# Attention outputs of twelve heads packed by transfers for one projection, and an image of the keys and queries written in two parts, in an attention and feed-forward block on eight cores

## Chip, cores and metric

One Trainium2 chip, eight cores, one launch. Each core computes one sequence of the batch (512 tokens, 128 channels) by the same program and exchanges nothing with the others. The metric is the device time in microseconds of the slowest core.

## What is computed

```python
x = x + attention(layernorm(x))      # 16 heads of 8 channels, a bias by relative position, softmax
x = x + rwkv_ffn(layernorm(x))       # mixes each token with the token before it

def attention(x):                    # (8, 512, 128)
    q, k, v = x @ wq.T + bq, x @ wk.T + bk, x @ wv.T + bv
    attn = softmax(q k^T / sqrt(8) + rel_bias[bucket(j - i)])
    return (attn @ v) @ wo.T + bo

def rwkv_ffn(x):
    xr, xk = mu_r * x + (1 - mu_r) * x_prev, mu_k * x + (1 - mu_k) * x_prev
    return sigmoid(xr @ W_r.T) * (relu(xk @ W_k.T) ** 2 @ W_v.T)
```

## The kernel before

The program of a core is written out by hand, one instruction stream for each engine, tied by semaphores. An engine works its stream strictly in order, and so does SP (SyncE), which issues nearly all transfers: a wait in it holds back every transfer that stands behind it.

**Attention by pairs of heads.** The 16 heads form eight pairs (0 to 7). q and k are each split in three bf16 parts (high, mid, low, in the tile `parts`: 128 channels, q or k, part, 512 tokens), and the scores of one head are one product over 48 rows, six slots for each of its 8 channels, which pair the parts. The stacked operands are `k_stack` (96 rows of two heads, one for each pair) and `q_stack` (one for each head). For pairs 0 and 1 TensorE builds them with selection matrices (`select_k`, `select_q`). For pairs 2 to 7 SP writes the parts into DRAM, in `image[1]` (k) and `image[0]` (q), each row repeated in the slots that want it (`write_image`, three transfers each, L447), and reads them back as stacks (`load_stacks`, L452 and L455). It writes channels 32 to 127 at once: 288, 192 and 96 KB for k and the same for q.

**Bias.** `bias_tab` holds a Toeplitz table of the bias for each head, partly filled by GpSimd and ScalarE, partly loaded from a line in DRAM (`load_tab`, L431, 128 KB for a pair). `band_tab` holds it as three bf16 parts for the second pass (`load_band`, L437), 60 KB three times for heads 0 to 3, 180 KB three times for heads 4 to 15.

**Ticks.** TensorE goes through ticks t (the loop around L700). In tick t it makes the scores of maximum tile t (`max_scores`, L554): 64 tiles, eight for each pair (`TILES`), so pair 2 begins at tile 16, pair 3 at 24, pair 4 at 32. VectorE adds the bias to a tile and takes the maxima of its rows (`maximum`, L1020); it waits for the pair's table (`tab_loaded`) at its first tile. TensorE waits for the pair's stacks (`stacks_loaded`) there, and for the two score banks, so it runs at most two tiles ahead of VectorE. GpSimd splits the eight maxima into two bf16 parts (`split_shift`). They become rows of `q_stack`, for pairs 2 to 6 by a transpose in tick 8(p+1)+2, a copy by ScalarE (L809) and a transfer of 4 KB (`load_shift`, L460), for the others directly. Then TensorE makes the scores again in the other orientation (`exp_scores`, L607, and the band of the bias, L614), 32 units of 128 keys and two heads, unit e in the ticks t and t+1. Units 0 to 7 stand at the ticks in `FIRST_EXPS`, unit 8 (pair 2) at tick 30, unit 30 at tick 74. ScalarE takes the exponential (L826), and TensorE multiplies by v (`p_v`, L642). Four heads make a group (0 to 3, `LAST` = 3). The product of a group lies in rows 32j to 32j+8 of a 128-row tile, 8 rows of outputs and one row of sums for head j.

**Normalising and projecting.** The group's product is copied to `o_t[g]`. VectorE transposes the sums, inverts them and spreads the inverses (L1029, L1036, L1041), and GpSimd multiplies (`multiply_inverse`, L1242, semaphore `o_normed`). Group 3 is done in two halves of 256 tokens by VectorE alone (L1111, `last_o_normed`). `project_groups` (L652) multiplies each block of 128 tokens by `wo_pad[:, g]`, the output weights of group g spread over the 32-row places with zero rows between them, and adds up the four groups in PSUM. Groups 0 and 1 of the first half are projected in tick 74, group 2 of it and groups 0 to 2 of the second half behind the last product with v, group 3 of either half when it is normalised. Each of these 16 fp32 products appears as two records.

**Feed-forward.** VectorE adds the residual (L1128) and normalises. Meanwhile TensorE runs `WARM_FFN` = 16 products on a tile of zeros (L515), which nothing reads, and then transposes (L780). The products with the mixed weights (L786), `W_r` (L792) and `W_v` (L798) follow, with ScalarE (a table load at L930, copies at L934 and L939) and VectorE between them.

**SP's order** from 6.5 us on: the bias line to DRAM; all remaining weights (320 KB, L472); the table of pair 0; `qconst`; `bo`; `wo_pad` (256 KB, L480); the k image; the band line to DRAM (L485, after GpSimd has split it); the table of pair 1; the q image; the band of heads 0 to 3; a wait for both images; the stacks and the table of pair 2; the band of heads 4 to 15; the stacks and table of pair 3; then for p = 2 to 6 the stacks and table of pair p+2 and the shift rows of pair p.

## Time and profile before

| | us |
|---|---|
| median of 3 runs (lowest, highest) | 97.32 (97.04, 98.28) |
| the profiled execution's own time | 97.78 |
| its span on the slowest core (core 4) | 96.0 |
| spans of its eight cores, 0 to 7 | 92.0, 93.7, 93.8, 95.4, 96.0, 94.2, 93.7, 91.9 |

The span runs from the first to the last instruction of a core; 1.78 us of the profiled execution's time lie around it. All times in rows count from the span's start. Rows are of core 4 unless they say otherwise. PE is TensorE's products, PEld its weight loads, DVE VectorE, ACT ScalarE, POOL GpSimd, SPq SyncE issuing transfers. The time of a transfer to its landing counts from the start of its issue.

### The profile page before, as it was taken

The page shows a single profiled execution, that of the slowest core. Times are in us where ns is not written, and L with a number is a line of the kernel's source. Part 1 is how long each engine was busy: PE and PEld are TensorE (multiplying, and loading weights), DVE is VectorE, ACT ScalarE, POOL GpSimd, SP SyncE. Part 2 cuts the span into 40 slices and gives each one's busy share as a digit, 9 for nine tenths or more (in the row PEclk, how much of TensorE's full clock was granted, in tenths as well). Part 3 has the DMA queues.
Part 4 walks back from the last instruction along what each step waited for, and adds up shares of the span by engine and source line. Part 5 has one row for each costly group of instructions (what it writes and reads, how often), then busy time and mean ns, then how long its engine had stood idle before and what let it go on. Part 6 is the DMA issues. An engine that isn't in the chain of part 4 may idle for free.

```text
span 96.0 us, 3018 instructions; the slowest of 8 cores (91.9 to 96.0 us)
## 1 busy us (share of the span) xinstructions
PE 86.0 (90%) x1235; PEld 50.4 (53%) x1235; DVE 70.2 (73%) x212; ACT 59.1 (62%) x92; POOL 28.1 (29%) x59
## 2 busy tenths in 40 slices
PE   6999899999992399999999899998999999998940
PEld 2244743355431146548744477544676697954930
DVE  4686289988770688898999989999953603885670
ACT  1484764575688047947899479896578771057720
POOL 7998779948610000101001510012210130000000
PEclk9999999999999958999999999999999999999997
DMA  1845788783365991006052050000000000000003
GB/s 23 190 125 143 73 177 281 83 235 81 81 47 113 218 176 16 7 15 124 6 100 48 27 111 7 2 7 5 0 7 0 0 7 0 0 0 0 7 0 109
DMA packets 8588, 6.36 MB, mean 66 GB/s; under 512 B 2653, under 2 KB 8286, under 8 KB 8574
## 3 DMA queue, kind: packets, MB, share of 16 engines
q1 hardware_dynamic: 8238, 5.97, 30.7%
q8 instruction: 10, 0.16, 0.7%
q10 hardware_dynamic: 336, 0.20, 0.7%
q14 instruction: 4, 0.03, 0.1%
HBM read 4.66 MB, written 1.48 MB: 64 GB/s over the span
## 4 chain that ended last, share of the span: by engine, by line
PE 54%; DVE 19%; DMA 15%; SPq 4%; issue 2%; ACT 1%; POOL 0%; DVEq 0%; ACTq 0%
DVE ps_max L1020 12%; PE ps_out L642 9%; PE ps_max L554 9%; PE ps_exp L607 9%; DMA q_image<-parts 8%; DMA bias_tab<-bias_line_dram 7%; PE ps_max L515 7%; PE ps_out L515 4%; PE ps_exp L614 4%; PE ps_max L652 2%; PE ps_max L786 2%; PE ps_exp L652 2%; SPq L447 2%; PE ps_misc L642 2%; DVE maxes L1020 1%
## 5 line engine op out<-in xcount | busy, mean ns | idle before, releaser
L1020 DVE CUSTOM_DVE_ANT_0 ps_max<-ps_max,bias_tab 128x512 f32<-128x512 f32 x64 | 42.8, 710 | 7.7 <-DMA bias_tab<-bias_line_dram 3.9
L826 ACT ACTIVATE probs<-ps_exp 128x1024 f32<-128x1024 f32 x32 | 32.6, 1023 | 14.8 <-PE ps_exp L614 14.5
L554 PE MATMUL ps_max<-k_stack,q_stack 96*32 96x512 bf16 x256 | 28.5, 398 | 4.6 <-DVE maxes L1020 4.1
L607 PE MATMUL ps_exp<-q_stack,k_stack 116*32 116x512 bf16 x256 | 27.6, 391 | 0.0
L614 PE MATMUL ps_exp<-band_tab,bc_bits 96*32 96x128 bf16 (+4 forms) x256 | 20.1, 245 | 0.0
L642 PE MATMUL ps_out<-probs,v_sb 128*32 128x256 f32 (+1 forms) x200 | 18.5, 405 | 0.0
L554 PEld LDWEIGHTS ps_max<-k_stack,q_stack 96*32 96x32 bf16 x256 | 8.0, 96 | 17.1 <-DVE maxes L1020 11.9
L614 PEld LDWEIGHTS ps_exp<-band_tab,bc_bits 96*32 96x32 bf16 x256 | 9.9, 100 | 3.6 <-issue 0.4
L1221 POOL CAST shift_parts<-maxes 128x8 bf16<-128x8 f32 x8 | 1.5, 189 | 33.9 <-issue 26.3
L607 PEld LDWEIGHTS ps_exp<-q_stack,k_stack 116*32 116x32 bf16 x256 | 9.8, 98 | 2.9 <-DMA q_stack<-shift_rows 0.8
L1020 DVE DVE_READ_ACCUMULATOR2_ANT maxes<- 128x1 f32 x64 | 9.0, 141 | 0.0
L642 PEld LDWEIGHTS ps_out<-probs,v_sb 128*32 128x32 f32 x200 | 7.1, 110 | 1.7
L1242 POOL TENSOR_TENSOR o_t<-o_t,inverse_wide 128x512 f32<-128x512 f32 x3 | 3.8, 1278 | 11.7 <-DVE inverse_wide L1041 11.7
L515 PE MATMUL ps_max<-warm 128*64 128x512 bf16 x14 | 6.4, 634 | 1.0 <-DVE warm L1046 1.0
L905 ACT ACTIVATE k_stack<-bc_bits,k_scale 20x512 bf16<-20x512 bf16 x8 | 5.6, 713 | 0.2
L833 ACT ACTIVATE log_variance<-moments,eps_col 128x2 f32<-128x2 f32 x4 | 1.2, 296 | 7.3 <-DVE moments L971 7.2
L1208 POOL COPY bias_tab<-near_bias 128x768 bf16<-128x768 bf16 x6 | 5.0, 874 | 0.0
L531 PE MATMUL ps_exp<-parts,sel_bits 128*32 128x128 bf16 (+2 forms) x54 | 4.2, 308 | 0.0
L515 PEld LDWEIGHTS ps_max<-warm 128*64 128x64 bf16 x14 | 2.1, 166 | 3.5 <-issue 2.5
L1029 DVE STREAM_TRANSPOSE sums_t<-ps_misc 128x256 f32<-128x256 f32 x1 | 0.5, 450 | 4.5 <-PE ps_misc L642 4.5
L515 PE MATMUL ps_out<-warm 128*64 128x512 bf16 x16 | 3.6, 381 | 0.0
L882 ACT ACTIVATE q_stack<-ps_exp 96x384 bf16<-96x384 f32 (+1 forms) x4 | 2.2, 539 | 2.1 <-PE ps_exp L531 2.1
(138 smaller groups left out, 115.9 us busy)
## 6 DMA issues: line engine op xcount, KB each, us to landing
bias_tab<-bias_line_dram SPq DMA_DIRECT2D x8, 128.0 KB, 5.1
k_stack<-k_image SPq DMA_DIRECT2D x6, 96.0 KB, 2.5
q_stack<-q_image SPq DMA_DIRECT2D x12, 48.0 KB, 2.4
band_tab<-band_line_dram SPq DMA_DIRECT2D x3, 180.0 KB, 6.9
w_sb<-weights SPq DMA_DIRECT2D x1, 320.0 KB
q_stack<-qconst SPq DMA_DIRECT2D x2, 144.0 KB
k_image<-parts SPq DMA_DIRECT2D x1, 288.0 KB, 4.6
q_image<-parts SPq DMA_DIRECT2D x1, 288.0 KB, 5.7
```

Source lines behind the costliest of these rows:

```text
L515: pe.matmul(bank[0:P // 2, :], warm[:, :], warm[:, :].unsqueeze(1).broadcast_to([P, 2 * LEN // P, P // 2]), start=True, stop=True)
L531: mm = pe.matmul(bank[c * CHUNK:(c + 1) * CHUNK, cols], selection(SEL_Q + ((part * FIRST_PAIRS + p) * 2 + a) * MAX_ROWS, c), parts[:, 0, p ...
L554: mm = pe.matmul(ps_max[n % 2][c * CHUNK:(c + 1) * CHUNK, :], q_stack[0:MAX_ROWS, 2 * p + a, first:first + CHUNK], k_stack[0:MAX_ROWS, p, ...
L607: pe.matmul(ps_exp[e % 2][c * CHUNK:(c + 1) * CHUNK, a, :], k_stack[0:EXP_ROWS, p, first:first + CHUNK], q_stack[0:EXP_ROWS, 2 * p + a, :] ...
L614: mm = pe.matmul(ps_exp[e % 2][c * CHUNK:(c + 1) * CHUNK, a, kb * P:kb * P + width], bits(slice(0, PARTS * CHUNK), BC_CHUNK, CHUNK), band, ...
L642: mm = pe.matmul(bank[32 * j:32 * j + 32, first:end], v_sb[:, kb, GH * g + j, :], probs[g % 2][:, j // 2, j % 2, kb, first:end], start=kb ...
L652: mm = pe.matmul(proj_banks(half)[:, n, 0:DIM], o_t[g][:, blk * P:(blk + 1) * P], wo_pad[:, g, :], start=g == 0, stop=g == LAST)
L826: nc.scalar.activation(probs[g % 2][:, p % 2, :, kb, :], ps_exp[e % 2][:, :, :], ACT.Exp).then_inc(exped, 1)
L905: nc.scalar.activation(k_stack[MAX_ROWS:EXP_ROWS, p, :], bits(slice(MAX_ROWS, EXP_ROWS), BC_KEYS, LEN), ACT.Copy, scale=k_scale[MAX_ROWS:E ...
L1020: nc.vector.tensor_tensor_reduce(ps_max[n % 2][:, :], ps_max[n % 2][:, :], window, 1.0, -3.0e38, ALU.add, ALU.max, maxes[p % 2][:, a, qb:q ...
L1208: nc.gpsimd.tensor_copy(tab, near).then_inc(late_tab_filled, 1)
L1242: nc.gpsimd.tensor_tensor(o_t[g][:, :], o_t[g][:, :], inverse_wide[:, :], ALU.mult).then_inc(o_normed, 1)
```

## The change

- `wo_pad` (four groups with zero rows, 256 KB) becomes `wo_packed` (128 KB): its first half holds the weights of heads 0 to 11 in the rows 32j + 8g + d (j the head in its group, g the group, d the channel), its second those of group 3 in their old places.
- A new tile `o_packed` is zeroed by GpSimd. When group g (0 to 2) is normalised, SP moves its four heads of 8 rows (16 KB each) from `o_t[g]` into `o_packed` (`pack_output`, four transfers). Group 0 goes behind the shift rows of pair 5, groups 1 and 2 behind those of pair 6.
- TensorE projects `o_packed` once for each of the four token blocks, behind the last product with v, and adds group 3 as before: 8 products in place of 16. The products in tick 74 go.
- The k and q images are written in two parts. Channels 32 to 63 (pairs 2 and 3) come first, 96, 64 and 32 KB each; channels 64 to 127 follow, 192, 128 and 64 KB, after the tables of pairs 2 and 3. The band of heads 4 to 15 goes behind those, then `wo_packed` and the feed-forward weights.
- The store of the band line stands ahead of the k image. `W_v` of the attention and `wo` are loaded by themselves behind the table of pair 0. GpSimd prepares the feed-forward weights after `split_shift(3)` instead of after `split_shift(0)`.
- `WARM_FFN` falls from 16 to 13.

```diff
-WARM_START, WARM_NORM, WARM_STACKS, WARM_FIRST_TILE, WARM_FFN = 8, 6, 2, 2, 16
+WARM_START, WARM_NORM, WARM_STACKS, WARM_FIRST_TILE, WARM_FFN = 8, 6, 2, 2, 13
...
+            def pack_output(g):
+                sp.wait_ge(o_normed, g + 1)
+                for j in range(GH):
+                    sp.dma_start(o_packed[QUAD * j + HD * g:QUAD * j + HD * (g + 1), :],
+                                 o_t[g][QUAD * j:QUAD * j + HD, :]).then_inc(o_packed_loaded, 16)
...
-            sp.dma_start(w_sb[:, 2:7, :], weights[:, 2:7, :]).then_inc(rest_loaded, 16)
             sp.wait_ge(line_stored, 16)
             load_tab(0)
+            sp.dma_start(w_sb[:, WV:WO + 1, :], weights[:, WV:WO + 1, :]).then_inc(wv_loaded, 16)
+            sp.dma_start(bo_sb[:, :], bo_row).then_inc(wv_loaded, 16)
             sp.wait_ge(q_zeroed, 1)
...
-            sp.dma_start(bo_sb[:, :], bo_row).then_inc(rest_loaded, 16)
-            sp.dma_start(wo_pad[:, :, :], wo_padded).then_inc(rest_loaded, 16)
-            for part in range(PARTS):
-                write_image(part, 1)
             sp.wait_ge(band_split, PARTS)
             sp.dma_start(band_line_dram.rearrange("c h m -> h c m"), band_parts[:, :, :]).then_inc(band_stored, 16)
+            for part in range(PARTS):
+                write_image(part, 1, FIRST_CHANNELS, NEXT_CHANNELS, next_image_written)
             load_tab(1)
             for part in range(PARTS):
-                write_image(part, 0)
+                write_image(part, 0, FIRST_CHANNELS, NEXT_CHANNELS, next_image_written)
             sp.wait_ge(band_stored, 16)
             load_band(0, GH)
+            sp.wait_ge(next_image_written[1], 16 * PARTS)
+            load_k_stack(FIRST_PAIRS)
+            sp.wait_ge(next_image_written[0], 16 * PARTS)
+            load_q_stacks(FIRST_PAIRS)
+            load_tab(FIRST_PAIRS)
+            load_k_stack(FIRST_PAIRS + 1)
+            load_q_stacks(FIRST_PAIRS + 1)
+            load_tab(FIRST_PAIRS + 1)
+            for t in (1, 0):
+                for part in range(PARTS):
+                    write_image(part, t, NEXT_CHANNELS, P, image_written)
+            load_band(GH, HEADS)
+            sp.dma_start(wo_packed[:, :, :], wo_rows).then_inc(wo_loaded, 16)
+            sp.dma_start(w_sb[:, FR:FV + 1, :], weights[:, FR:FV + 1, :]).then_inc(ffn_loaded, 16)
             for t in range(2):
                 sp.wait_ge(image_written[t], 16 * PARTS)
-            for p in range(FIRST_PAIRS, FIRST_PAIRS + 2):
-                load_stacks(p)
-                load_tab(p)
-                if p == FIRST_PAIRS:
-                    load_band(GH, HEADS)
             for p in range(FIRST_LOADED, PAIRS - 1):
                 if p + FIRST_PAIRS < PAIRS:
-                    load_stacks(p + FIRST_PAIRS)
+                    load_k_stack(p + FIRST_PAIRS)
+                    load_q_stacks(p + FIRST_PAIRS)
                     load_tab(p + FIRST_PAIRS)
                 load_shift(p)
+                if p == 5:
+                    sp.wait_ge(o_packed_zeroed, 1)
+                    pack_output(0)
+            pack_output(1)
+            pack_output(2)
...
-            def project_groups(half, groups):
+            def project_output(half, last):
                 for n, blk in enumerate(half_blocks(half)):
-                    for g in groups:
-                        mm = pe.matmul(proj_banks(half)[:, n, 0:DIM], o_t[g][:, blk * P:(blk + 1) * P],
-                                       wo_pad[:, g, :], start=g == 0, stop=g == LAST)
+                    mm = pe.matmul(proj_banks(half)[:, n, 0:DIM], (o_t[LAST] if last else o_packed)[:, blk * P:(blk + 1) * P],
+                                   wo_packed[:, int(last), :], start=not last, stop=last)
...
-                if e == EXP_UNITS - 2:
-                    pe.wait_ge(shift_placed, 2 * len(DIRECT_PAIRS))
-                    pe.wait_ge(o_normed, LAST - 1)
-                    project_groups(0, range(LAST - 1))
...
-            pe.wait_ge(o_normed, LAST)
-            project_groups(0, [LAST - 1])
+            pe.wait_ge(shift_placed, 2 * len(DIRECT_PAIRS))
+            pe.wait_ge(wo_loaded, 16)
+            pe.wait_ge(o_packed_loaded, 16 * GH * LAST)
             pe.wait_ge(exped, EXP_UNITS)
-            project_groups(1, range(LAST))
+            for half in range(HALVES):
+                project_output(half, False)
             for half in range(HALVES):
                 pe.wait_ge(last_o_normed, half + 1)
-                project_groups(half, [LAST]).then_inc(out_projected, 1)
+                project_output(half, True).then_inc(out_projected, 1)
             keep_warm(ps_out[:, :], WARM_FFN)
...
+            nc.gpsimd.memset(o_packed[:, :], 0.0).then_inc(o_packed_zeroed, 1)
...
             for p in range(1, PAIRS):
                 split_shift(p)
+                if p == 3:
+                    prepare_ffn_weights()
```

## Rows read from the trace of the kernel before

**Rows 1.** Spans and mean granted clock of the cores, the slowest and the fastest
```profile
core 4: 96.0 us, clock 0.975
...
core 7: 91.9 us, clock 1.000
```
**Rows 2.** Chain of waits of core 4: start us, us, what
```profile
16.26 7.60 DMA q_image<-parts
...
24.24 0.43 SPq L455
...
25.17 6.80 DMA bias_tab<-bias_line_dram
...
75.10 1.09 PE ps_max L652 x8
...
80.96 0.64 PE ps_max L652 x4
81.60 1.34 PE ps_exp L652 x12
82.94 0.45 PE ps_max L652 x4
83.39 0.62 PE ps_exp L652 x4
84.00 3.57 PE ps_out L515 x16
```
**Rows 3.** VectorE's timeline, core 4: start us, us, instruction, idle time before it
```profile
32.00 0.70 DVE L1020 CUSTOM_DVE_ANT_0 ps_max<-ps_max,bias_tab 128x512 f32<-128x512 f32 x1 [3.88 <-DMA bias_tab<-bias_line_dram]
...
82.81 0.42 DVE L1111 TENSOR_TENSOR o_t<-ps_out,inverse_wide 128x256 f32<-128x256 f32 x1
...
87.22 0.60 DVE L991 TENSOR_SCALAR zn<-x,moments,rstd 128x128 f32<-128x128 f32 x2
```
**Rows 4.** Stretches of core 4: PE, PEld, DVE, ACT, POOL busy, clock, DMA share, GB/s
```profile
30.00:32.00 2.00, 0.00 (x0) 0.00 (x0) 0.00 (x1) 0.89 (x2) 0.00 (x0) 1.00 0.67 183
...
34.00:36.00 2.00, 1.97 (x28) 1.08 (x27) 1.64 (x6) 0.69 (x1) 0.00 (x0) 0.50 0.97 187
```
**Rows 5.** VectorE's timeline, core 7: tiles 15 and 16
```profile
27.97 0.73 DVE L1020 CUSTOM_DVE_ANT_0 ps_max<-ps_max,bias_tab 128x512 f32<-128x512 f32 x1
...
28.84 0.70 DVE L1020 CUSTOM_DVE_ANT_0 ps_max<-ps_max,bias_tab 128x512 f32<-128x512 f32 x1
```
**Rows 6.** Issues of transfers on SP, core 4: start us, us
```profile
15.24 1.61 SPq L447 DMA_DIRECT2D q_image<-parts  x3
...
40.67 0.76 SPq L460 DMA_DIRECT2D q_stack<-shift_rows  x1
...
59.56 6.52 SPq L460 DMA_DIRECT2D q_stack<-shift_rows  x2
```
**Rows 7.** Transfers issued at 16.3, 24.2 to 25.1 and 42.9 on core 4: KB, us to landing
```profile
q_image<-parts SPq DMA_DIRECT2D x1, 96.0 KB, 7.6
...
q_stack<-q_image SPq DMA_DIRECT2D x2, 48.0 KB, 2.0
...
bias_tab<-bias_line_dram SPq DMA_DIRECT2D x1, 128.0 KB, 3.3
```
**Rows 8.** Waits of core 7's PE: waited for, total us, times, longest
```profile
PE ps_exp L607 <- DMA band_tab<-band_line_dram: 0.3, 1, 0.3
```
**Rows 9.** ScalarE's timeline, core 4
```profile
76.98 1.02 ACT L826 ACTIVATE probs<-ps_exp 128x1024 f32<-128x1024 f32 x1 [0.77 <-PE ps_exp L614]
...
86.15 1.28 ACT L930 ACT_TABLE_LOAD   x1
...
88.04 0.66 ACT L934 ACTIVATE z_t<-ps_exp 128x256 f32<-128x256 f32 x2 [0.60 <-PE ps_exp L780]
```
**Rows 10.** GpSimd's timeline, core 4, group 2
```profile
76.31 1.28 POOL L1242 TENSOR_TENSOR o_t<-o_t,inverse_wide 128x512 f32<-128x512 f32 x1 [5.89 <-DVE inverse_wide L1041]
```
**Rows 11.** TensorE's weight loads, core 4, tick 30
```profile
42.62 0.10 PEld L607 LDWEIGHTS ps_exp<-q_stack,k_stack 116*32 116x32 bf16 x4 [0.28 <-DMA q_stack<-shift_rows]
```

More of the change, by code:

```diff
@@ L48 @@
 FIRST_CHANNELS = FIRST_HEADS * HD
+NEXT_CHANNELS = 2 * FIRST_CHANNELS
 def bucket_first(k):
@@ L439, in load_band, with write_image @@
                         [[1, CHUNK], [BAND_LINE, end - first], [1, BAND]])).then_inc(band_loaded[int(first > 0)], 16)
-            def write_image(part, t):
+            def write_image(part, t, first, end, written):
                 sp.wait_ge((qk_high, qk_mid, qk_low)[part], K_PIECES if t else len(PIECES))
@@ L445, in write_image, with load_k_stack, load_q_stacks @@
                 apart = slots[1] - slots[0] if len(slots) > 1 else 1
-                rows = image[t][FIRST_HEADS:].rearrange("h (d s) t -> (h d) s t", s=SLOTS)
+                rows = image[t][first // HD:end // HD].rearrange("h (d s) t -> (h d) s t", s=SLOTS)
                 sp.dma_start(rows[:, slots[0]:slots[-1] + 1:apart, :],
-                             parts[FIRST_CHANNELS:P, t, part, :].unsqueeze(1).broadcast_to(
-                                 [P - FIRST_CHANNELS, len(slots), LEN])).then_inc(image_written[t], 16)
-            def load_stacks(p):
+                             parts[first:end, t, part, :].unsqueeze(1).broadcast_to(
+                                 [end - first, len(slots), LEN])).then_inc(written[t], 16)
+            def load_k_stack(p):
                 sp.dma_start(k_stack[0:MAX_ROWS, p, :], image[1][2 * p:2 * p + 2].rearrange("a r t -> (a r) t")
                              ).then_inc(stacks_loaded[p], 16)
+            def load_q_stacks(p):
                 for a in range(2):
```

31 lines of the change are left out of this document (19 added, 12 removed).

## The prediction

> **What bounds the kernel now.** I first compared the cores. All run one program, yet the spans go from 91.9 to 96.0 us, and the slowest, which sets the time, is also the one with the lowest mean clock, 0.975 [rows 1]. So something differs between the cores that is not work. The chain of waits of core 4 shows where: it goes through the last piece of the q image (7.60 us) and then the table of pair 2 (6.80 us) [rows 2]. VectorE has done tile 15 by 28.1 and starts tile 16 only at 32.00, after 3.88 us of idle time that the table ended [rows 3]. TensorE, two tiles ahead at most, stops too: between 30 and 32 it does nothing, and between 34 and 36 the granted clock is 0.50, the lower level of 1.2 GHz, at a TensorE busy for 1.97 of 2.00 us [rows 4]. Core 7 is the control: its images landed earlier, its tile 16 starts 0.87 us after its tile 15 [rows 5], its clock stays at 1.000 and its span is 91.9 [rows 1]. The two cores start tile 16 3.16 us apart and end 4.1 us apart, so nothing that is lost there is made good later, and the low clock adds to it.
>
> At the end the chain runs on TensorE: 8 records of projection in tick 74 (1.09 us), the last products with v up to 80.96, then 12 + 4 records of projection (0.64 + 1.34), the last group's 4 + 4 (0.45 + 0.62), the 16 products on zeros (3.57), and then the transposes of the feed-forward part [rows 2].
>
> **Part one, the transfers.** The chain to the table of pair 2 has two long pieces. The q image's last part can't be issued before it is computed, at about 15.7, which stays: the three q issues run from 15.24 to 16.85 [rows 6]. Before, it stood behind 320 + 256 KB of weights, 576 KB of k image and 480 KB of q image. Now 192 KB of weights and `wo` shrink to 128 KB ahead of it, and the k and q parts are 192 KB each. Its landing time was 7.6 us; two of half the size in a quiet moment took 2.0 [rows 7]. I take 3.5, nearer to the quiet end since about a third of the bytes is left. Landing is then 16.3 + 3.5 = 19.8 (18.3 to 23.9). The two q stack issues take 0.93, from 24.24 to 25.17 [rows 2]: the table is issued at about 20.8 (19.3 to 24.9). It lands after 3.3 us when quiet [rows 7] and after 6.8 at worst [rows 2]; the transfers of pair 3 and the second image parts follow close behind it, so I take 5.0, the middle: 25.8 (22.6 to 31.7). Tile 16 can start on VectorE at 28.6, tile 15 of core 7 at 27.97 plus the tile's cadence of 0.65 (0.73 less the overlap with the next) [rows 5]. So the stall goes with 2.8 us to spare, and at the bad end of both terms 3.1 us of it stay.
>
> What is late next? The stacks and table of pair 3 are issued right behind, by 22.9, and are wanted 8 tiles after tile 16, at about 34. Then come six image parts of 768 KB together, the band of 540 KB, `wo_packed` and three weight matrices, the wait for the images, the stacks and table of pair 4, and the shift rows of pair 2. At the 183 to 187 GB/s of core 4's busy stretches [rows 4] the 768 KB need 4.2 us and all 1.63 MB 8.7, so the images are written by about 29 and the queue is drained by 33. Pair 4 is wanted 16 tiles after tile 16, at 28.6 + 16 x 0.73 = 40 or so: about 6 us of cover. The band is wanted at tick 30, 1 to 2 us ahead of that. GpSimd's four operations on weights move to a place after `split_shift(3)` and its zeroing of `o_packed` stands where it idles; its next product with inverses comes only when VectorE has spread them, so I cost both at nothing (0 to 0.5). The V products in ticks 6 to 9 now wait for 128 KB issued ahead of `qconst`, earlier than the 320 + 256 KB did.
>
> The sum, from core 4's execution: going over to a core without a stall is 96.0 - 91.9 = -4.1 us. Core 7 itself lost a little to the same traffic: 0.87 instead of 0.65 at tile 16 [rows 5], and 0.3 us of TensorE waiting for the band of heads 0 to 3 [rows 8], whose transfers now have less in front. That is another -0.5 (0 to -0.9).
>
> **Part two, the projection and the packing.** Tick 74 loses 8 records, 1.09 us [rows 2]. ScalarE can follow for the most part: before the exponential of unit 30, at 76.98, it sat idle for 0.77 us until TensorE delivered [rows 9], and TensorE needs it again only after unit 31. I take the last product with v to end at 80.96 - 1.0 = 79.9, and VectorE's last half of group 3, which ends at 82.81 + 0.42 = 83.23 [rows 3], at 82.2, the first 0.8 before it.
>
> But TensorE now waits for `o_packed`. Group 2 is normalised at 76.31 + 1.28 = 77.6 [rows 10]. SP then issues four transfers. The nearest row is the shift rows' transfer, also from one place of SBUF to another: issued at 40.67 in 0.76 us [rows 6], it lets TensorE go at 42.62 [rows 11], 1.95 us after. Other issues take 0.4 to 0.5 us (three q parts in 1.61 [rows 6]). I take 0.6 each: the last is issued at 79.4 and landed at 81.4. Bounds: 0.4 each with 1.9 to land gives 80.7; 0.8 each with 2.5 to land gives 82.5, and with the 7.6 of a loaded queue 87.6, but between 76 and 81 nothing else moves. So TensorE idles from 79.9 to 81.4. Then 8 records at 0.11 to 0.14 each (1.34 / 12, 1.09 / 8 [rows 2]) take 1.0, and the last group's 0.45 + 0.62: the end is at 83.5, where before it was at 84.0. Of the removed work (16 of 32 records, about 2 us) 0.5 us is left; 1.1 us would be left if the transfers landed by 80.9, since VectorE's second half at 82.2 bounds it, and with 82.5 it is a loss of 0.6. Groups 0 and 1 are packed long before and cost SP only idle time; the shift rows of pair 6 stand behind four issues of group 0, some 2.5 us, and there are over 5 us between them and those of pair 5 (two issues from 59.56 to 66.08 [rows 6]).
>
> The Trainium skill speaks against twelve transfers of 16 KB ("DMA: Bandwidth & Descriptors", Rules for kernel authors): small ones should be joined into one, since below 64 KB one pays mostly overhead. If each of the last four paid its overhead in turn, that would be the third rival below. The trace speaks for another outcome: two q stack transfers issued one behind the other within 0.93 us land 2.0 us after their issue each [rows 2, 7], so they run side by side.
>
> **Part three, three products on zeros fewer.** They take 3.57 / 16 = 0.22 each, 0.67 together [rows 2]. What then holds the transposes is VectorE's last normalised block, at 87.22 + 0.60 = 87.82, and ScalarE's table load, which ends at 87.43, against its first copy at 88.04 [rows 3, 9]. So at most 0.6 is left; I take -0.5 (0 to -0.7).
>
> The sum: 96.0 - 4.1 (stall) - 0.5 (core 7's small losses) - 0.5 (projection and packing) - 0.5 (zeros) = 90.4 us of span. With 1.78 us around the span (97.78 less 96.0) it is 92.2. The median before, 97.32, is 0.46 below the profiled execution. A smaller stall would explain that, and it would vanish with the stall, as may something around the span, which would stay: I carry over half of it, 92.0. A measurement of this kernel tells about 2% from no change.
>
> **The rivals.**
> 1. Part of the stall stays on the slowest of eight cores. For: the worst landings, 7.6 and 6.8, come together on core 4 already, and they give 31.7 against 28.6, a stall of 3.1. Against: two thirds of the traffic ahead of them is gone. A stall of 1.5 to 2 gives 93.8, the full 3.1 gives 95.1 and, with a fallen clock, some 96.
> 2. The packing eats more than it gives: the landing at 82.5 instead of 81.4, with the clock fallen in the idle time before it. For: on core 4 the clock fell behind an idle time [rows 4]. Against: that one lasted over 2 us, this one 1 to 2.6. It costs 1.1 + 0.5: 93.6.
> 3. The four last transfers run one after the other: 4 x 1.95 = 7.8 from 77.6 gives 85.4, 4.0 later than I take: 96.0, within 2% of before. Two transfers in flight at once speak against it. The rule of the Trainium skill cited above leads to this rival.
> 4. Slower than before: SP's single queue. The second image parts, the wait for them, the stacks and table of pair 4 and the shift rows of pair 2 now stand in one line behind pair 3. With the worst rows (last image issue about 27, landing 7.6 later, 1.8 of issues, table 6.8) pair 4 comes at 43.2, 3 us after its tile 32 at about 40: 95.5 with a fallen clock. It becomes slower than before only where pair 4 lands after some 45, that is where the queue backs up for 2 us more than these rows give; at 46.5 the time is 92.0 + 6.5 = 98.5. Against: at the rate of rows 4 the queue is drained by 33.
>
> **How the numbers follow.** The forecast, no stall and a packing that pays a little, 90.5 to 93.0: 0.68. Rival 1: 0.18, nearly all of it faster by over 2%. Rival 2: 0.07, faster. Rival 3: 0.03, same. Rival 4: 0.04, half of it slower, half same. With a hundredth of rival 1 on the side of no change, faster by over 2% has 0.92, within 2% 0.06, slower 0.02. The predicted time is 92.0. The low end 90.5 is 92.0 with the packing landed early, the full gain from the zeros and no small losses before tile 16 (-0.6, -0.2, -0.4), and the other half of the 0.46. The high end 94.8 takes in rival 2 and most of rival 1.
>
> **What would show it.** Right: VectorE's wait for the table gone or under 0.5 us on all cores, clock 1.000 everywhere, spans of the eight cores within 1 us of each other; tile 16 near 28; no L652 between the last score units; TensorE idle for 1 to 2 us before the packed projection, ended by the transfer into `o_packed`; the transposes released by VectorE or ScalarE's table load, not by the products on zeros. Wrong: a wait for a table or stacks at tile 16, 24 or 32; a wait for the band or the shift rows at tick 30; the packed rows landing after 83; a clock of 0.5 behind any of these.

## The result and the profile after

| | before | after |
|---|---|---|
| median of 4 runs, us (lowest, highest) | 97.69 (97.04, 98.28) | 94.66 (94.53, 94.70) |
| the profiled execution's own time | 97.78 | 94.69 |
| its span on the slowest core | 96.0 (core 4) | 92.9 (core 7) |
| last product with v to the end of the projection | 3.04 | 4.1 to 4.2 on five cores, 5.8 on three |

The ratio of the two is 0.9689, with an interval of 0.9616 to 0.9761: the kernel after is 3.1% faster. Medians take in every execution, and ratios leave out the slow ones, those over 1.5% above the kernel's fastest or with one die over 1% longer than the other at a lower clock. Forecast were 92.0 us, 5.5% below the median of before that the prediction had. The direction is right and 94.66 lies inside 90.5 to 94.8. But it is there only because the upper end took in rivals 1 and 2: the forecast proper ended at 93.0, and rival 2 was priced at 93.6. The gain is a little over half of what was forecast, so one term of the sum is well off.

The view of the cores already says where to look. Against [rows 1], the spans are shorter and closer together, but three cores have a clock of 0.975 or 0.976, and those three are the slowest.

```profile
core 0: 90.5 us, clock 0.996
core 1: 92.6 us, clock 0.975
core 2: 91.4 us, clock 0.999
core 3: 90.8 us, clock 1.000
core 4: 90.5 us, clock 0.999
core 5: 92.8 us, clock 0.975
core 6: 90.5 us, clock 0.995
core 7: 92.9 us, clock 0.976
```

**The stall at tile 16 is gone.** Next, the timeline of SP on core 7, the slowest: start, duration, issues. It answers to [rows 6].

```profile
14.31 2.02 SPq L452 DMA_DIRECT2D q_image<-parts  x3
...
20.44 0.78 SPq L462 DMA_DIRECT2D q_stack<-q_image  x2
21.25 0.42 SPq L436 DMA_DIRECT2D bias_tab<-bias_line_dram  x1
...
36.36 0.77 SPq L467 DMA_DIRECT2D q_stack<-shift_rows  x1
```

And the timeline of VectorE on the same core, against [rows 3] and [rows 5]. The first two rows are the tiles 15 and 16, the third is the last normalised block of group 3, and the fourth the residual, which waits for the projection.

```profile
27.61 0.73 DVE L1041 CUSTOM_DVE_ANT_0 ps_max<-ps_max,bias_tab 128x512 f32<-128x512 f32 x1
...
28.49 0.70 DVE L1041 CUSTOM_DVE_ANT_0 ps_max<-ps_max,bias_tab 128x512 f32<-128x512 f32 x1
...
77.73 0.42 DVE L1132 TENSOR_TENSOR o_t<-ps_out,inverse_wide 128x256 f32<-128x256 f32 x1
80.94 0.42 DVE L1149 TENSOR_TENSOR x<-ps_max,x_acc 128x256 f32<-128x256 f32 x1 [2.79 <-PE ps_max L679]
```

The table of pair 2 is issued at 21.25 instead of 25.17 [rows 2] and lands 3.4 us later, at 24.7. Tile 16 starts at 28.49 with no releaser beside it, where core 4 of before started it at 32.00 [rows 3]. No VectorE on any of the eight cores waits for the table, and tile 16 starts between 27.36 and 28.49 on all of them.

A second wait of before has gone with it. TensorE waited for the band of heads 0 to 3, 0.2 to 1.2 us on five of the eight cores, longest on core 2 (total, times, longest). In after it waits for it on none.

```profile
PE ps_exp L607 <- DMA band_tab<-band_line_dram: 1.2, 1, 1.2
```

**The new loss is at the end.** The chain of waits of core 7 after the last product with v of group 2, against the end of [rows 2]:

```profile
71.14 0.72 DVE inverse_wide L1062
71.97 1.33 POOLq L210
73.33 0.62 SPq L473
73.95 0.45 issue
74.40 0.65 SPq L473
75.10 0.63 SPq L473
75.78 1.99 DMA o_packed<-o_t
77.77 0.25 issue
78.02 1.11 PE ps_max L679 x4
79.13 0.85 PE ps_exp L679 x4
79.98 0.87 PE ps_max L679 x4
80.94 0.43 DVE x L1149
```

The chain no longer runs through the last scores and the products with v. It runs through GpSimd's multiplication of group 2, SP's four issues and the last one's flight. VectorE had its last normalised block at 77.73 + 0.42 = 78.15, so that it isn't what holds the projection. TensorE on this core, then on core 6 (two timelines, the bracket is the idle time before and what ended it):

```profile
78.02 1.11 PE L679 MATMUL ps_max<-wo_packed,o_packed 128*128 128x128 f32 x4 [2.14 <-DMA o_packed<-o_t]
78.92 1.06 PE L679 MATMUL ps_exp<-wo_packed,o_packed 128*128 128x128 f32 x4
79.78 1.06 PE L679 MATMUL ps_max<-wo_packed,o_t 128*128 128x128 f32 x4
80.63 1.04 PE L679 MATMUL ps_exp<-wo_packed,o_t 128*128 128x128 f32 x4
```

```profile
76.88 0.68 PE L679 MATMUL ps_max<-wo_packed,o_packed 128*128 128x128 f32 x4 [2.12 <-DMA o_packed<-o_t]
77.39 0.61 PE L679 MATMUL ps_exp<-wo_packed,o_packed 128*128 128x128 f32 x4
77.84 0.61 PE L679 MATMUL ps_max<-wo_packed,o_t 128*128 128x128 f32 x4
78.29 0.61 PE L679 MATMUL ps_exp<-wo_packed,o_t 128*128 128x128 f32 x4
```

The same 16 records follow on the same idle time, 2.14 and 2.12 us, and take 3.65 us on core 7 (78.02 to 81.67) and 2.02 on core 6 (76.88 to 78.90). The stretches of the two cores (length, then busy time of PE, PEld, DVE, ACT, POOL, and the granted clock in the third column from the end) tell them apart:

```profile
76.00:78.00 2.00, 0.00 (x0) 0.01 (x1) 1.93 (x8) 0.00 (x0) 0.00 (x0) 1.00 0.07 17
78.00:80.00 2.00, 1.98 (x10) 2.00 (x11) 0.16 (x1) 0.00 (x0) 0.00 (x0) 0.52 0.00 0
80.00:82.00 2.00, 2.00 (x10) 1.64 (x10) 1.02 (x4) 0.00 (x0) 0.00 (x0) 0.62 0.00 0
```

```profile
78.00:80.00 2.00, 2.00 (x15) 1.35 (x14) 1.41 (x7) 0.00 (x0) 0.00 (x0) 1.00 0.00 0
```

On core 7 the clock is at 0.52, practically the lower level of 1.2 GHz, just when the projection runs. On core 6 it stays at 2.4 GHz. Cores 1 and 5 do as core 7. Over all four runs of the kernel, 10 of 32 spans of a core come with a mean clock of 0.978 or less, and in three of the four runs the slowest core is one of them. In the other one it isn't (core 1, 92.7 us at a clock of 1.000), so the clock is not the only thing that makes a core late. That run has no trace.

**The accounts of core 7, before and after.** Its tile 63 starts 0.36 us earlier (65.14, 64.78). From there to the end of the last product with v it takes 11.10 us where every core took 11.86 or 11.87 before, -0.77 (the tick 74 without projection). From the last product with v to the end of the projection it takes 5.79 instead of 3.04, +2.75. From there to the end of the products with `W_v` 7.61 instead of 8.26, -0.65. 91.9 - 0.36 - 0.77 + 2.75 - 0.65 = 92.87: that is the span of 92.9.

### The profile page after: what moved, and what is told of

Same layout as the page of the kernel before. It is cut to its first block, busy times and chain, and to the rows that moved or that the text cites. A ratio compares the mean times of both kernels' runs of the same rounds, so it can differ in the third digit from the quotient of the medians.

```text
span 92.9 us, 3003 instructions; the slowest of 8 cores (90.5 to 92.9 us)
## 1 busy us (share of the span) xinstructions
PE 83.9 (90%) x1216; PEld 48.7 (52%) x1216; DVE 69.5 (75%) x212; ACT 59.1 (64%) x92; POOL 28.6 (31%) x60
## 4 chain that ended last, share of the span: by engine, by line
PE 53%; DVE 28%; DMA 6%; issue 4%; SPq 2%; POOLq 1%; ACT 1%; DVEq 0%; POOL 0%
DVE ps_max L1041 16%; PE ps_max L582 11%; PE ps_out L670 8%; PE ps_exp L635 6%; DMA rb_sb<-rel_bias 4%; PE ps_max L543 3%; PE ps_exp L559 3%; PE ps_exp L642 2%; DMA o_packed<-o_t 2%; PE ps_max L679 2%; SPq L473 2%; DVE sums_t L1050 2%; DVE inverse_wide L1062 2%; PE ps_max L807 2%; DVE maxes L1041 2%
## 5 line engine op out<-in xcount | busy, mean ns | idle before, releaser
L582 PE MATMUL ps_max<-k_stack,q_stack 96*32 96x512 bf16 x256 | 27.4, 384 | 1.3 <-DVE maxes L1041 1.0
L635 PE MATMUL ps_exp<-q_stack,k_stack 116*32 116x512 bf16 x256 | 26.8, 381 | 0.3 <-ACT probs L847 0.3
L642 PE MATMUL ps_exp<-band_tab,bc_bits 96*32 96x128 bf16 (+4 forms) x256 | 19.6, 240 | 0.0
L1076 DVE SCALAR_TENSOR_TENSOR qk_f<-ps_max,qk_bias,parts 128x256 f32<-128x256 f32 x2 | 0.9, 478 | 2.9 <-ACT parts L888 2.9
```

Source lines behind the costliest of these rows:

```text
L582: mm = pe.matmul(ps_max[n % 2][c * CHUNK:(c + 1) * CHUNK, :], q_stack[0:MAX_ROWS, 2 * p + a, first:first + CHUNK], k_stack[0:MAX_ROWS, p, ...
L635: pe.matmul(ps_exp[e % 2][c * CHUNK:(c + 1) * CHUNK, a, :], k_stack[0:EXP_ROWS, p, first:first + CHUNK], q_stack[0:EXP_ROWS, 2 * p + a, :] ...
L642: mm = pe.matmul(ps_exp[e % 2][c * CHUNK:(c + 1) * CHUNK, a, kb * P:kb * P + width], bits(slice(0, PARTS * CHUNK), BC_CHUNK, CHUNK), band, ...
```

## The experiments

All of them are timed against the kernel before on the same chip. Ratios are to those runs.

**e1: the transfers alone.** The kernel after, with the projection and the zeros of before (and its weights of 256 KB, in the late place):

```diff
-WARM_START, WARM_NORM, WARM_STACKS, WARM_FIRST_TILE, WARM_FFN = 8, 6, 2, 2, 13
+WARM_START, WARM_NORM, WARM_STACKS, WARM_FIRST_TILE, WARM_FFN = 8, 6, 2, 2, 16
...
-            for half in range(HALVES):
-                project_output(half, False)
+            project_groups(1, range(LAST))
```

> The transfers in their new order, with the projection of before: 16 products, four of them in tick 74, nothing packed, 16 products on zeros. Theory (the new order gives all of the gain and the packing gives nothing on the slowest core): no core waits for a table at tile 16, no clock falls; the changed kernel's core 7 ended its last product with v at 75.9, this one ends it 1.1 later and then takes the 15.0 us that the kernel before took from there (80.96 to 96.0): span 92.0, time 93.8, ratio to before 0.96, some 0.9 us faster than the changed kernel. Rival (the packing helps too, by the 0.5 us that I predicted, and the three products on zeros fewer by another 0.5): 95.7 or more, slower than the changed kernel by 1 us.

Measured: 94.95 us (93.92 to 97.04), ratio 0.973 (0.9626 to 0.9835). In the traced execution no core waits for the table, the lowest clock is 0.991, spans are 90.9 to 91.9, and the tail (last product with v to the end of the projection) is 3.04 us. The time lies between the 93.8 of the theory and the 95.7 of its rival; the longest span is the theory's (92.0), 1.0 below that of after. The transfers alone give practically all that the whole change gives. But another wait has come up, at tick 30, where unit 8 wants the shift rows of pair 2 (waits of core 6: total, times, longest):

```profile
PEld ps_exp L622 <- DMA q_stack<-shift_rows: 2.3, 3, 1.9
```

**e2: the packing alone.** The kernel before, with `pack_output`, `project_output` and 13 products on zeros. The transfers of the images, tables and weights keep their places; only the projection's weights shrink from 256 to 128 KB, as they do in after.

```diff
+            pack_output(1)
+            pack_output(2)
...
-                    project_groups(0, range(LAST - 1))
...
+            pe.wait_ge(o_packed_loaded, 16 * GH * LAST)
```

> The transfers in the order of before, with the twelve heads packed, 8 products in place of 16 and 13 products on zeros. Theory: the stall at tile 16 stays (2 to 4 us on most cores); at the end TensorE waits 2.1 us for the packed rows. Where the clock doesn't fall behind that wait, 15.7 us pass from the last product with v to the end, where it does, 17.0, against 15.0 before, and the last product with v is 1.1 earlier: 97.3 to 98.6, ratio 1.00 to 1.01. Rival (the packing helps): 96.7 or less, ratio 0.99.

Measured: 96.96 us over 10 runs, ratio 0.9967 (0.9912 to 1.0023): no difference that can be told, and between the two expectations, so it decides for neither. The stall stays: seven cores wait 0.9 to 2.7 us for the table at tile 16, and core 0 waits 2.0 for the band of heads 0 to 3 ahead of it. TensorE idles for 1.50 to 1.55 us before the packed projection, here on core 6, the tail is 3.5 to 3.6, and no core's projection slows down (0.61 us for the second four records on all eight).

```profile
81.41 0.68 PE L664 MATMUL ps_max<-wo_packed,o_packed 128*128 128x128 f32 x4 [1.51 <-issue]
```

**e3: nothing but the clock.** Nine products on zeros fill TensorE's idle time ahead of the wait for `o_packed`:

```diff
+WARM_PACK = 9
...
+            pe.wait_ge(exped, EXP_UNITS)
+            keep_warm(ps_exp[0][:, 0, :], WARM_PACK)
             pe.wait_ge(o_packed_loaded, 16 * GH * LAST)
-            pe.wait_ge(exped, EXP_UNITS)
```

> The changed kernel with nine products on zeros (2.0 us) put between the last product with v and the wait for the packed rows; nothing reads them. Theory (the cores of 92.6 to 92.9 us are slower because the clock falls behind the idle 2.1 us): clock 0.995 or more on all cores, no granted clock under 0.9 between 76 and 82, the slowest core at 91.6, time 93.4. Rival (something else lowers the clock of those cores, or the idle time is not what does it): the same three or so cores stay at 0.975 and the time at 94.6.

Measured: 93.97 us, ratio 0.9641 (0.9552 to 0.973). In its four runs no core of 32 has a clock below 0.992, against the 10 of 32 at 0.978 or less in after. TensorE's timeline on core 3:

```profile
75.81 2.13 PE L544 MATMUL ps_exp<-warm 128*64 128x512 bf16 x9
77.87 0.71 PE L680 MATMUL ps_max<-wo_packed,o_packed 128*128 128x128 f32 x4
78.42 0.61 PE L680 MATMUL ps_exp<-wo_packed,o_packed 128*128 128x128 f32 x4
```

The projection starts 1.99 us behind the last product with v, nearly as late as in after, and then takes its 2.0 us. So it was the idle time that lowered the clock, and not something else about those cores, and the landing alone costs a tail of 4.04 us. The time is 0.6 above the 93.4 expected. The slowest core of the trace (92.1) isn't slow by its clock (0.994). It and core 1 waited 1.1 and 1.8 us for the shift rows of pair 2.

**e4: two groups packed instead of three.** Group 2, the late one, is multiplied in its old rows; 12 products in place of 8:

```diff
-            pack_output(2)
...
-            pe.wait_ge(o_packed_loaded, 16 * GH * LAST)
+            pe.wait_ge(o_packed_loaded, 16 * GH * (LAST - 1))
...
+                for which in range(2):
+                    pe.matmul(proj_banks(half)[:, blk % HALF_NB, 0:DIM], (o_packed, o_t[LAST - 1])[which][:, blk * P:(blk + 1) * P],
+                              wo_packed[:, which, :], start=which == 0, stop=False)
```

> The changed kernel with groups 0 and 1 packed only; group 2 is projected from its own tile, so 12 products in place of 16, and no transfer stands between its normalising and its projection. Theory (the late packing of group 2 is what costs): TensorE doesn't idle after the last product with v, VectorE's second half of group 3 bounds the projection, the last products of it end 2.9 us behind the last one with v instead of 4.1, no clock falls: span 90.4, time 92.2, ratio 0.945. Rival (the cost lies in the tail behind, in VectorE's or ScalarE's chain): 94 or more.

Measured: 93.92 us, ratio 0.9658 (0.9582 to 0.9734). TensorE's timeline on core 2, last product with v, first and last of the projection:

```profile
76.39 0.69 PE L669 MATMUL ps_out<-probs,v_sb 128*32 128x256 f32 x8
77.00 0.49 PE L795 MATMUL ps_max<-wo_packed,o_packed 128*128 128x128 f32 x2
...
79.41 0.71 PE L678 MATMUL ps_exp<-wo_packed,o_t 128*128 128x128 f32 x4
```

There is no idle time any more: the tail is 3.04, and the lowest clock of a core in the trace is 0.988. From the end of the projection to the end of `W_v` it takes 7.81 us against 8.26, so the three products on zeros are worth 0.45. So far as expected. But the time expected was 92.2, and 1.7 us are missing. The time is the rival's (94), yet not from the place that the rival named, the tail behind, which is shorter. The missing time lies elsewhere: on core 2, tile 0 starts at 17.11 (14.8 to 16.3 in e1). On core 3, TensorE waits at tick 30. Its rows there, SP's issue and TensorE's weight load:

```profile
35.42 0.77 SPq L467 DMA_DIRECT2D q_stack<-shift_rows  x1
...
39.02 0.10 PEld L634 LDWEIGHTS ps_exp<-q_stack,k_stack 116*32 116x32 bf16 x4 [2.00 <-DMA q_stack<-shift_rows]
```

The 4 KB take 3.6 us from issue to use where they took 1.95 before [rows 6, 11]. On this core the table of pair 4, issued just ahead at 32.79, took 8.0 us to land.

**e5: e4, with `wo_packed` and the feed-forward weights behind the shift rows of pair 2.** If it is traffic that delays the shift rows, 384 KB less of it (the three-group tile is 192 KB) should free them.

```diff
-            sp.dma_start(wo_packed[:, :, :], wo_rows).then_inc(wo_loaded, 16)
-            sp.dma_start(w_sb[:, FR:FV + 1, :], weights[:, FR:FV + 1, :]).then_inc(ffn_loaded, 16)
...
+                if p == FIRST_LOADED:
+                    sp.dma_start(wo_packed[:, :, :], wo_rows).then_inc(wo_loaded, 16)
+                    sp.dma_start(w_sb[:, FR:FV + 1, :], weights[:, FR:FV + 1, :]).then_inc(ffn_loaded, 16)
```

> The kernel with groups 0 and 1 packed, with the transfers of wo_packed and the feed-forward weights (384 KB) issued behind the shift rows of pair 2 instead of ahead of the stacks of pair 4. Theory (what the kernel with two groups packed still loses on some cores is the transfer of the shift rows of pair 2, which queues behind a drain of 2 MB: TensorE waited 1.7 to 2.0 us for it in tick 30 on cores 3 to 5): no core waits over 0.6 us for shift rows in tick 30, the eight tiles of pair 3 and the gap to pair 4 take 6.2 to 6.4 us on all cores instead of 7.0 to 8.1 on three, slowest span 91.0 to 91.6, time 93.0 to 93.4. Rival (it is the stacks and the table of pair 4 themselves that crowd the shift rows out): the wait stays at 1.5 us or more on some cores, time 93.9.

Measured: a median of 94.09 us over 7 runs (93.02 to 102.73), ratio 0.9629 (0.9562 to 0.9695). The longest wait for the shift rows is 0.5 us on any core, and tiles 24 to 32 take 6.2 to 6.3 us on all of them (e4: up to 8.07). The waits of core 5, the longest:

```profile
PEld ps_exp L635 <- DMA q_stack<-shift_rows: 1.1, 3, 0.5
```

The waits came out as expected in this one trace. The time didn't: 93.0 to 93.4 were expected, and it can't be told from e4's. The slowest core is again one whose tile 0 started late (core 2, 16.88).

**e6: nothing packed**, the 16 products all behind the last product with v, 13 products on zeros:

```diff
-            pe.wait_ge(o_packed_loaded, 16 * GH * LAST)
+            pe.wait_ge(o_normed, LAST)
...
-                project_output(half, False)
+                project_groups(half, range(LAST))
```

> The changed kernel with nothing packed and nothing projected in tick 74: all 16 products stand behind the last product with v (four of them as before for the last group). Theory (packing two groups is worth the 8 records it removes from TensorE where that bounds, 0.11 us each, less what VectorE's last half hides): the projection ends 3.7 us behind the last product with v, against 3.0 with two groups packed and 4.1 with three; time 0.5 to 0.7 over that of the kernel with two groups packed, 94.3 to 94.6. Rival (VectorE's last half hides all of it): 3.1 us, and the same time.

Measured: 94.25 us, ratio 0.9684 (0.9617 to 0.9752), tail 3.77 (expected 3.7). So the packing of three groups, at 4.12 with the clock kept, has a longer tail than none, and two groups at 3.04 have the shortest. The whole stretch from the start of tile 63 to the end of `W_v`, which lies behind the stall and the waits for the shift rows of pair 2, says the same: 23.16 us in before and e1, 23.20 to 23.31 in after where the clock holds and 24.50 on core 7, 23.11 in e3, 22.85 in e6 and 21.95 in e4. The times don't resolve this: in the traced execution (96.23 us) cores 0 and 1 waited 2.5 and 2.3 us for the shift rows.

The four that follow ask which part of the transfers cures the stall.

**e7: the whole image, everything else as after.** Channels 32 to 127 are written at once, as before; weights and band stay late.

```diff
-                write_image(part, 1, FIRST_CHANNELS, NEXT_CHANNELS, next_image_written)
+                write_image(part, 1, FIRST_CHANNELS, P, next_image_written)
...
-                write_image(part, 0, FIRST_CHANNELS, NEXT_CHANNELS, next_image_written)
+                write_image(part, 0, FIRST_CHANNELS, P, next_image_written)
```

> The changed kernel with the k and q images written at once, all 96 channels, in the place of the first parts; the weights stay late and the band line early. Theory (the split of the image is what takes the stall away, since the q image's last part queues behind the first five): SP waits for the q image until 22.5 to 24 instead of 20.4 on core 7 and 18 to 20 elsewhere, the table of pair 2 lands at 28 to 30, and some cores wait for it 0.5 to 2 us at tile 16; time 95 to 96. Rival (the later weights alone cure it, 448 KB less ahead of the images): no wait for the table over 0.3 us, time 94.6 or less, since the queue behind is shorter too.

Measured: 94.56 us, ratio 0.9634 (0.9548 to 0.9721). SP waits up to 4.7 us for the q image and the table is issued up to 24.7, but it then lands in 3.3 to 4.8; three cores wait for it, by 1.3, 0.8 and 0.5 us, and four wait 0.3 to 0.8 us for the band of heads 0 to 3. The waits are those of the theory and the time is the rival's, so each is right in part. TensorE's wait for the packed rows is 1.6 to 1.7 us here, without the piece of 0.45 in SP's issues, and no core's projection slows down.

**e8: the image split, the weights early.** e1 with the projection's and the feed-forward weights back near the front:

```diff
             sp.dma_start(bo_sb[:, :], bo_row).then_inc(wv_loaded, 16)
+            sp.dma_start(wo_packed[:, :, :], wo_rows).then_inc(wo_loaded, 16)
+            sp.dma_start(w_sb[:, FR:FV + 1, :], weights[:, FR:FV + 1, :]).then_inc(ffn_loaded, 16)
...
             load_band(GH, HEADS)
-            sp.dma_start(wo_packed[:, :, :], wo_rows).then_inc(wo_loaded, 16)
-            sp.dma_start(w_sb[:, FR:FV + 1, :], weights[:, FR:FV + 1, :]).then_inc(ffn_loaded, 16)
```

> The kernel with the transfers alone changed (old projection, 16 products on zeros), but with wo_packed in its old size (256 KB) and the feed-forward weights (192 KB) issued early again, right behind the weights for V. The split of the image, the early band line and the late band of heads 4 to 15 stay. Theory as it stands after the run with the whole image (what took the stall away is mostly the weights moved behind the images, the split is worth a microsecond at most): the table of pair 2 lands about 2 us later than without them, SP waits for the q image until 21 to 23, and some cores wait up to 1 us at tile 16; the queue behind is 448 KB shorter, so no core waits over 0.6 us for shift rows in tick 30; time 94 to 95. Rival (split and order suffice): no wait for the table over 0.2 us on any core, tile 16 at 27.4 to 28.9, time 93.9.

Measured: 94.04 us, ratio 0.9592 (0.95 to 0.9684). No core waits for the table and tile 16 starts at 27.34 to 28.19 on cores 0 to 7, so that the place of the weights isn't what cures the stall. The rival held, in its waits and nearly in its time (93.9). A miss in it: the shift rows were expected to wait 0.6 at most, and they waited 1.7 on core 7 and 1.1 on core 3:

```profile
PEld ps_exp L622 <- DMA q_stack<-shift_rows: 2.2, 3, 1.7
```

Here the weights weren't in the way. So what e5 moved is not all that delays the shift rows.

**e9: only the weights late**, on the kernel before (`wo_pad` and the feed-forward weights are loaded behind the table of pair 3):

```diff
-            sp.dma_start(w_sb[:, 2:7, :], weights[:, 2:7, :]).then_inc(rest_loaded, 16)
...
-            sp.dma_start(wo_pad[:, :, :], wo_padded).then_inc(rest_loaded, 16)
...
+            sp.dma_start(wo_pad[:, :, :], wo_padded).then_inc(ffn_loaded, 16)
+            sp.dma_start(w_sb[:, FR:FV + 1, :], weights[:, FR:FV + 1, :]).then_inc(ffn_loaded, 16)
```

> The kernel before with one change: wo_pad and the three feed-forward weight matrices (448 KB) are issued behind the stacks and table of pair 3 instead of ahead of the images, and GpSimd prepares them after split_shift(3). Image whole, band of heads 4 to 15 still behind the table of pair 2, packing none. Theory (the bytes ahead of the images make the stall): the wait for the table at tile 16 falls from 2 to 4 us to 0 to 1.3, as in the run with the whole image, time 94.5 to 95.5. Rival (the band of heads 4 to 15, 540 KB issued right behind the table of pair 2, slows that table's landing, 6.8 us, and the stall needs the reorder): the table takes over 6 us to land, the wait stays 1.5 us or more on several cores, time 96 or more.

Measured: 96.63 us, ratio 0.9847 (0.9758 to 0.9937). The stall stays on six of the eight cores, 1.5 us or more on four of them, as the rival had it, though the table lands in over 6 us on one core only. The longest, on core 6:

```profile
DVE ps_max L1023 <- DMA bias_tab<-bias_line_dram: 3.4, 1, 3.4
```

**e10: only the band late**, on the kernel before:

```diff
                 load_tab(p)
-                if p == FIRST_PAIRS:
-                    load_band(GH, HEADS)
+            load_band(GH, HEADS)
```

> The kernel before with one move: the band of heads 4 to 15 (540 KB in three transfers) is issued behind the table of pair 3 instead of right behind the table of pair 2. Image whole, weights early, nothing packed. Theory (two things made the stall: the table of pair 2 was issued late, at 24 to 26, and then landed slowly, in 5 to 7 us, because the band followed it into the rings; the run with the whole image and a late band landed it in about 4.2 us, the run with late weights and an early band in 6.3): the table lands 4 to 4.6 us after its issue at 24 to 26, so tile 16 starts at 28 to 30.4, the wait for the table is 0 to 2 us on the cores, 1.5 to 2.5 less than before, time 95 to 96. Rival (the landing time depends on what is in flight from before the table's issue, the images and the first band): the table still takes 5.5 us or more, time 97 or more.

Measured: 96.38 us over 10 runs, ratio 0.9949 (0.9877 to 1.0021). That is no difference that can be told, and above the 95 to 96 expected. The landing has the median expected (4.5 us), but takes 5.9 on core 5, and the table is still issued as late as 25.8. The wait is beyond the 2 us expected on core 5:

```profile
DVE ps_max L1019 <- DMA bias_tab<-bias_line_dram: 3.0, 2, 2.6
```

Over the eight cores of each trace, the table of pair 2:

| | image | weights | band | issued, median | issue to landing, median | longest wait |
|---|---|---|---|---|---|---|
| before | whole | early | behind pair 2 | 25.2 | 5.6 | 3.9 |
| e10 | whole | early | late | 24.8 | 4.5 | 2.6 |
| e9 | whole | late | behind pair 2 | 24.1 | 5.2 | 3.4 |
| e7 | whole | late | late | 23.6 | 4.2 | 1.3 |
| e8 | split | early | late | 21.6 | 4.9 | 0 |
| e1 | split | late | late | 20.8 | 4.2 | 0 |
| after | split | late | late | 20.3 | 4.4 | 0 |

Splitting the image brings the issue 3.3 to 3.6 us forward (e7 to after, which differ in nothing else ahead of the table, and before to e8, which differ also in the band and its line), the late weights about 1 (before to e9, e8 to e1). With the late band the landing is 1.0 to 1.1 shorter (before to e10, e9 to e7). This last figure isn't firm: e1, e3 to e6 and after issue all this in one order, and their medians go from 4.2 to 5.3. The band or the weights alone leave a stall of 2.6 or 3.4; both without the split leave 1.3; the split and the band without the weights leave none. The split alone, on the kernel before, has no run.

## Why the prediction was half right

**The stall: right, by its steps.** The table was taken to be issued at about 20.8 and landed at 25.8, tile 16 to start at 28.6. On core 7 it was 21.25, 24.7 and 28.49. The landing of the table was overrated (5.0 against 3.4 here, but 5.1 to 5.5 on cores 0 to 3), and nothing hangs on it. The prediction gave the shorter landing of the image to the bytes ahead of it, weights and image together. Of the two the split counts most for the issue of the table (3.3 us against about 1), but it is not the only way: e7 does without it and keeps a stall of 1.3 us at most. Rival 1, part of the stall staying, didn't occur.

**The small losses before tile 16: 0.36 of the 0.5, and one reading was wrong.** Tile 63 of core 7 starts 0.36 earlier. The prediction took the 0.87 between tiles 15 and 16 [rows 5] for a loss of 0.2, but they lie 0.87 or 0.88 apart on all eight cores of after too. What went is the wait for the band [rows 8].

**The projection and the packing: the step that failed.** Forecast was -0.5: -1.0 for tick 74, then +0.5 behind the last product with v. Measured is -0.77 + 2.75 = +1.98 on the cores that set the time, 2.5 us off, and -0.77 + 1.08 = +0.31 on those that kept their clock. Three sizes in it are off:
- the landing of the last packed rows, 2.14 us behind the last product with v where 1.5 was taken. The 0.6 for an issue holds (0.62 to 0.65) and so does the 1.9 to 2.0 us of flight (0.25 more until TensorE goes), but 0.45 us lies between the first issue and the second, on all cores of this kernel. In e2 and e7 that gap isn't there and TensorE waits 1.5 to 1.7.
- the clock. The sum had the 16 records in some 2.0 us, as on core 6 (2.02). On cores 1, 5 and 7 they take about 3.65. This is 1.6 us, the largest piece of the miss. e3 shows the cause: the same landing with TensorE busy leaves all 32 clocks at 0.992 or more.
- tick 74, which gave 0.77 and not 1.0.

This is rival 2, which had a chance of 0.07 and was priced at 1.6 us more than the forecast (1.1 for the landing, 0.5 for the clock). Measured is 2.5 more, the other way round: 0.6 for the landing and its issues, 1.6 for the clock, 0.2 for tick 74. The argument held against it in the prediction, that the idle time on core 4 had lasted longer, was too weak: the prediction itself put the new one at 1 to 2.6 us, and it measured 2.14. "Clock 1.000 everywhere" and "spans within 1 us" were named as what would show the forecast right, and both are refuted (0.975 to 1.000, 90.5 to 92.9).

**The products on zeros: the size is right, but what they gave depends on the projection ahead.** Forecast -0.5. From the end of the projection to the end of `W_v` it is -0.45 in e4, -0.28 on the cores of after that kept their clock (8.26, 7.98) and -0.65 on core 7 (7.61). The difference isn't the zeros'. With three fewer of them this stretch follows VectorE, which starts on the residual of the first half, and the first half of the projection ends 0.61, 0.45 and 0.83 us before the second in the three. Counted from the end of the first half it is 8.4 us in all of them, against 8.9 before. So on the cores that kept their clock the projection, the packing and the zeros together gave -0.77 + 1.08 - 0.28 = 0.03 us, that is nothing, and on core 7 they cost 1.3.

**The sum.** The forecast span was 90.4. Cores 0, 4 and 6 have 90.5, but not by the forecast's steps alone, and so by luck: they lose 0.8 more at the projection than forecast and 0.2 more at the zeros, and they start tile 16 at 27.4 rather than 28.6, since their tile 0 starts about 1 us earlier than core 7's (14.8, 15.9). On core 7 it is 90.4 + 2.48 (projection and packing) + 0.14 (small losses) - 0.15 (zeros) = 92.87. The time around the span is 1.79 us (1.78 before). Half of the 0.46 between the profiled execution and the median was carried over; the profiled execution of after lies at its median, so it wasn't there to carry.

**Rival 3, the transfers in turn, didn't occur.** The four are issued over 3.08 us on core 7 (the last at 75.78) and all have landed 1.99 us after the last issue starts. The rule of the Trainium skill on joining small transfers ("DMA: Bandwidth & Descriptors", Rules for kernel authors) is agreed with in one respect: here the four of 16 KB cost 0.6 us of SP's time each, in turn and on the path. The trace disagrees with reading it as four full overheads in a row.

**Rival 4, SP's single queue, has the right place and the wrong price.** The stacks and the table of pair 4 are never late enough to make the kernel slower than before. But the shift rows of pair 2, which stand behind them, keep TensorE waiting for up to 0.7 us in after (core 3), where 0.3 to 0.4 is the least on any core, and for 2.0 to 2.5 in e4 and e6. The prediction put the cover of pair 4 at about 6 us and the cost of the queue at nothing. This loss is not in core 7's account (0.3 us there). It, and the late start of tile 0 on single cores, are what the traces show in the way of the shorter tails of e3, e4 and e6; that these make up the whole of the missing time isn't shown. Why it comes and goes isn't settled: it was gone in e5 and e7 and there in e8, each in a single trace.

**What the times don't resolve.** e3 to e8 lie at ratios of 0.959 to 0.968 beside 0.969, with intervals of 0.007 to 0.01 on either side. None is shown to be faster than the kernel after. By the traces, the transfers give practically all of the gain, the packing of three groups gives none and costs where the clock falls, and the packing of two groups has the shortest tail.

## What to carry to other kernels

When a transfer is late, ask which part of it is wanted first: a third of an image written first brought the issue of the wanted table 3.3 us forward, where moving weights away gave 1. Pack or gather by transfer only what is ready early: the last group's four small transfers lay on the path with issues of 0.6 each and 2 us of flight, and cost more than the products they saved (from the start of tile 63 to the end of `W_v`, 22.85 us without packing, 23.20 or more with three groups, 21.95 with two). An idle time of TensorE has two prices, its own length (2.1 us here) and the clock of what follows (1.6 us on three of eight cores). The second was the larger part of the miss; cost it on the slowest core, since only some cores pay it.

## What the runs showed of the hardware that was not expected

- The same idle time of TensorE, 2.12 to 2.14 us, was followed by a clock of 0.52 on core 7 and of 1.00 on core 6. In the trace of after 3 of 8 cores fell, in the traces of e2 and e7, with 1.5 to 1.7 us, none of 16. Over four executions each, 10 of 32 spans of a core have a mean clock of 0.978 or less in after, none in e7 and none in e3, where the time is filled. What decides between cores with equal idle times isn't known. The three that fell are among the four that start tile 0 at 15.6 or later, but the fourth, core 2, idled longest (2.21 us) and kept its clock.
- SP's second of the four last issues came 0.45 us late on all cores of after, and not in e2 or e7 (0.04 us there). The cause is open.
- Tile 0 starts between 14.7 and 17.1 us by core and kernel. VectorE's wait for the first load of x is 0.3 to 1.6 us in these traces but doesn't explain it: cores 2 and 3 of e4 both waited 1.5 and started tile 0 at 17.11 and 14.97. Once the stall is gone, this is as large as any other difference between cores, and the latest start is the slowest core in e4 and e5.
- The landing of one 128 KB table took from 3.2 to 6.8 us, its median over eight cores 5.2 to 5.7 where the 540 KB of the band stood right behind it (before, e2, e9) and 4.2 to 5.3 where they came later (the other nine traces). The two ranges overlap, so that a part of the difference may be chance.
